# Attention with a gathered expert gate: two sets of row buffers, and the gather for a tile issued one step ahead

**Trace summary.** The page is one execution under the profiler, slowest core; times in us unless marked ns, Lnnn a source line. Parts: engine busy times, 40 slices in busy tenths (PEclk is TensorE's granted clock), DMA queues, the critical chain, the costliest instruction groups (busy, mean ns, idle before and its releaser), DMA issues.

```text
span 4376.2 us, 65137 instructions
## 1 busy us (share of the span) xinstructions
PE 4138.8 (95%) x21938; PEld 3553.4 (81%) x21938; DVE 2434.2 (56%) x4360; ACT 1879.8 (43%) x3872; POOL 938.2 (21%) x1315
## 2 busy tenths in 40 slices
PE   4699999999999999999899998999989999899997
PEld 4588888888889999999788887888878888787885
DVE  7534444343435445544566666666666666766566
ACT  2333333333334444444444455444554444544444
POOL 5200000000000000000333343323333333323333
PEclk9799999999999999999999999999999999999999
DMA  7553333333334444444200022000130001200001
GB/s 261 197 177 115 110 116 114 115 111 105 109 114 158 146 146 146 158 146 146 76 25 10 24 70 86 25 10 24 59 97 11 24 18 62 83 27 25 16 24 63
DMA packets 302630, 388.24 MB, mean 89 GB/s; under 512 B 14096, under 2 KB 205584, under 8 KB 302480
## 3 DMA queue, kind: packets, MB, share of 16 engines
q1 hardware_dynamic: 282080, 331.02, 23.4%
q0 software_dynamic: 11520, 37.76, 2.9%
q10 hardware_dynamic: 8880, 17.56, 1.0%
HBM read 327.76 MB, written 58.53 MB: 88 GB/s over the span
## 4 chain that ended last, share of the span: by engine, by line
PE 41%; DVE 4%; issue 4%; ACT 2%; DMA 1%; POOL 0%; DVEq 0%; ACTq 0%; POOLq 0%; SPq 0%
PE a_ps L1308 9%; PE a_po L1334 8%; PE a_pm L1258 7%; PE a_pm L1351 6%; PE a_ppt L1322 5%; PE a_pm L1273 3%; PE a_ps L1273 1%; PE a_ppt L1284 1%; PE a_ps L1311 1%; DMA a_yg<-expert_out,a_idx 1%; DVE a_nmax L1537 1%; ACT a_wh L1454 1%; DVE a_wl L1573 0%; DVE a_ptl L1549 0%; DVE a_yg L1594 0%
## 5 line engine op out<-in xcount | busy, mean ns | idle before, releaser
L788 PE MATMUL e_up<-e_xth,e_up_hi 128*128 128x512 f32 (+1 forms) x2128 | 764.9, 359 | 4.7 <-DVE e_xtl L879 4.7
L788 PE MATMUL e_up<-e_xtl,e_up_hi 128*128 128x512 f32 (+1 forms) x2128 | 763.6, 359 | 0.0
L788 PE MATMUL e_up<-e_xth,e_up_lo 128*128 128x512 f32 (+1 forms) x2128 | 763.6, 359 | 0.0
L887 DVE TENSOR_TENSOR e_h<-e_up,e_gate 128x512 f32<-128x512 f32 (+1 forms) x266 | 163.8, 616 | 1057.4 <-ACT e_gate L838 1057.4
L838 ACT ACTIVATE e_gate<-e_up 128x512 f32<-128x512 f32 (+1 forms) x266 | 143.1, 538 | 1124.1 <-PE e_up L788 1124.1
L1186 POOL TENSOR_SCALAR a_prob<-a_prob,a_recip 128x896 f32<-128x896 f32 (+7 forms) x512 | 395.8, 785 | 971.4 <-DVE a_recip L1542 970.5
L1549 DVE TENSOR_TENSOR a_ptl<-a_ppt,a_pth 128x512 fp32r<-128x512 f32 x576 | 385.7, 686 | 329.1 <-ACT a_pth L1441 329.1
L1441 ACT ACTIVATE a_pth<-a_ppt 128x512 fp32r<-128x512 f32 x576 | 331.2, 596 | 526.7 <-PE a_ppt L1322 526.7
L1431 ACT ACTIVATE a_prob<-a_ps,a_nmax 128x896 f32<-128x896 f32 (+7 forms) x512 | 379.2, 742 | 293.5 <-DVE a_nmax L1537 293.0
L788 PEld LDWEIGHTS e_up<-e_xth,e_up_hi 128*128 128x128 f32 x2128 | 399.9, 188 | 54.9 <-issue 5.1
L788 PEld LDWEIGHTS e_up<-e_xth,e_up_lo 128*128 128x128 f32 x2128 | 400.0, 188 | 48.9
(11 more groups left out here) (252 smaller groups left out, 8488.2 us busy)
## 6 DMA issues: line engine op xcount, KB each, us to landing
e_raw<-in_L_ffn_w SPq DMA_DIRECT2D x405, 512.0 KB, 3.8
a_raw<-in_L_attn_Wq SPq DMA_DIRECT2D x16, 1024.0 KB, 5.1
a_raw<-in_L_attn_Wo SPq DMA_DIRECT2D x16, 1024.0 KB, 5.7
expert_out<-e_yo ACTq DMA_DIRECT2D x10, 1024.0 KB, 6.1
r_xin<-in_L_attn_x SPq DMA_DIRECT2D x8, 1024.0 KB, 7.6
xn_rows<-r_xn SPq DMA_DIRECT2D x8, 1024.0 KB, 5.3
xt_hi<-r_xth SPq DMA_DIRECT2D x8, 1024.0 KB, 12.8
xt_lo<-r_xtl SPq DMA_DIRECT2D x8, 1024.0 KB, 13.2
```

The lines of the kernel that those rows point to most:

```text
L788: last = nc.tensor.matmul(p_up[m % 2][k][:, 0:n], ws[:, m % ROOM, k, d, :], xs[:, d, 0:blocks * P].rearrange("p (b t) -> p b t", t=P)[:, : ...
```

**Old kernel.**

| what | us |
|---|---|
| time, median of 3 (4382.16 to 4383.41) | 4383.4 |
| the profiled execution's own time | 4377.99 |
| its span in the trace | 4376.2 |
| TensorE busy | 4138.8 (95%) |
| VectorE busy | 2434.2 (56%) |
| ScalarE busy | 1879.8 (43%) |
| GpSimd busy | 938.2 (21%) |

**Computes.**

```python
xn = layernorm(x)
s = attention(xn, Wq, Wk, Wv, Wo)      # causal, 16 heads of 128, 4 kv heads, rotary with a scale
g = silu(moe(xn, gate_w, w1, w2, w3))  # 8 experts of width 1792, the best two of each token, weighted
out = x + s * g
```

**Change tried.** The two row buffers `yg`, the slot numbers `idx`, the weights `wcol` and the x tile `xo` exist twice, and tiles take them in turn. GpSimd issues the gather for tile j+1 at the end of its step for tile j, after the last scaling of probabilities, and that for the first tile of the next batch at the end of a batch's last gating step; the one for the very first tile follows the first rotary sum. A gather waits for the result of the tile two before. SyncE loads the x tile one step ahead too. To make room, the mask that is built at the start lives in a part of `qk`, so GpSimd waits for the mask's rounding before the first rotary sum. The functions that use the buffers take the set by the tile's number; the work itself stays the same.

```diff
@@ -1000,6 +999,7 @@
         rc = sb("a_rc", [P, 5, HD])
         rs = sb("a_rs", [P, 5, HD])
         qk = sb("a_qk", [P, 5, HD])
+        mask = qk[:, 0, :]
         vr = [sb(f"a_vr{n}", [P, HD]) for n in range(2)]
         qth = sb("a_qth", [P, GROUP, P], F32R)
         qtl = sb("a_qtl", [P, GROUP, P], F32R)
...
@@ -1018,10 +1018,10 @@
         acc = sb("a_acc", [P, STEPS, DM])
         pos = sb("a_pos", [P, 2, TILES], I32)
         weight = sb("a_weight", [P, 2, TILES])
-        idx = sb("a_idx", [P, 2], I32)
-        wcol = sb("a_wcol", [P, 2])
-        yg = [sb(f"a_yg{k}", [P, DM]) for k in range(2)]
-        xo = sb("a_xo", [P, DM])
+        idx = [sb(f"a_idx{n}", [P, 2], I32) for n in range(2)]
+        wcol = [sb(f"a_wcol{n}", [P, 2]) for n in range(2)]
+        yg = [[sb(f"a_yg{n}_{k}", [P, DM]) for k in range(2)] for n in range(2)]
+        xo = [sb(f"a_xo{n}", [P, DM]) for n in range(2)]
         p_s = [bank(f"a_ps{n}", 1024) for n in range(2)]
         p_pt = [bank(f"a_ppt{n}") for n in range(2)]
...
@@ -1045,10 +1045,11 @@
         p_turned, p_hi, p_lo, p_used = sem("a_p_turned"), sem("a_p_hi"), sem("a_p_lo"), sem("a_p_used")
         o_hi, o_lo = sem("a_o_hi"), sem("a_o_lo")
         wo_done, acc_added = sem("a_wo_done"), sem("a_acc_added")
-        idx_ready, gathered = sem("a_idx_ready"), sem("a_gathered")
-        xo_loaded, mixed, silu_done, gated, out_ready, out_stored = (
-            sem("a_xo_loaded"), sem("a_mixed"), sem("a_silu_done"), sem("a_gated"), sem("a_out_ready"),
-            sem("a_out_stored"))
+        idx_ready, gathered = sem("a_idx_ready"), [sem(f"a_gathered{n}") for n in range(2)]
+        mixed, silu_done, gated, out_ready = (
+            sem("a_mixed"), sem("a_silu_done"), sem("a_gated"), sem("a_out_ready"))
+        xo_loaded = [sem(f"a_xo_loaded{n}") for n in range(2)]
+        out_stored = [sem(f"a_out_stored{n}") for n in range(2)]
         block = ctx.enter_context(nc.Block())
...
@@ -1118,17 +1119,23 @@
                                   ).then_inc(wo_loaded, 16)
             def load_xo(b, j):
+
+                n = j % 2
+                if not isinstance(b, int) or b * STEPS + j >= 2:
+                    sp.wait_ge(out_stored[n], 16 * (STEPS // 2) * b + 16 * (j // 2))
+                nc.sync.dma_start(xo[n][:, :], x_rows[bass.ds((b * STEPS + j) * P, P), :]).then_inc(xo_loaded[n], 16)
+
+            def store_xo(b, j):
                 c = b * STEPS + j
-                sp.wait_ge(out_stored, 16 * c)
-                nc.sync.dma_start(xo[:, :], x_rows[bass.ds(c * P, P), :]).then_inc(xo_loaded, 16)
                 sp.wait_ge(out_ready, c + 1)
-                nc.sync.dma_start(out_rows[bass.ds(c * P, P), :], xo[:, :]).then_inc(out_stored, 16)
+                nc.sync.dma_start(out_rows[bass.ds(c * P, P), :], xo[j % 2][:, :]).then_inc(out_stored[j % 2], 16)
             load_x(0, 0)
             for i in range(1, STEPS):
                 load_x(0, i)
             nc.sync.dma_start(pos[:, :, :].rearrange("p k t -> p (k t)"), sc.pos).then_inc(tables_loaded, 16)
             nc.sync.dma_start(weight[:, :, :].rearrange("p k t -> p (k t)"), sc.weight).then_inc(tables_loaded, 16)
+            load_xo(0, 0)
             sp.wait_ge(qkv_lo, DC)
             load_wo(0)
             sp.wait_ge(wo_lo, GROUP)
...
@@ -1148,7 +1155,11 @@
                     if not final:
                         sp.wait_ge(kv_projected, count(it, j) + 1)
                         load_x(b + 1, j)
-                    load_xo(b, j)
+                    if j + 1 < STEPS:
+                        load_xo(b, j + 1)
+                    elif not final:
+                        load_xo(b + 1, 0)
+                    store_xo(b, j)
                     if j == 3 and not final:
                         weights(it, True)
                 if not final:
...
@@ -1208,24 +1220,24 @@
                 nc.gpsimd.tensor_tensor(vl[:, i, :], vr[i % 2][:, :], vh[:, i, :].bitcast(F32), ALU.subtract
                                         ).then_inc(v_split, 1)
-            def gather(c):
-
-                pool.wait_ge(out_ready, c)
-                pool.wait_ge(tables_loaded, 32)
+            def gather(b, j, turn):
+
+                c, n = b * STEPS + j, turn % 2
+                if not isinstance(b, int) or c >= 2:
+                    pool.wait_ge(out_ready, c - 1)
+                else:
+                    pool.wait_ge(tables_loaded, 32)
                 close_wait(pool, passed)
-                nc.gpsimd.tensor_copy(idx[:, :], pos[:, :, bass.ds(c, 1)].rearrange("p k o -> p (k o)")).then_inc(idx_ready, 1)
-                nc.gpsimd.tensor_copy(wcol[:, :], weight[:, :, bass.ds(c, 1)].rearrange("p k o -> p (k o)")).then_inc(idx_ready, 1)
+                nc.gpsimd.tensor_copy(idx[n][:, :], pos[:, :, bass.ds(c, 1)].rearrange("p k o -> p (k o)")).then_inc(idx_ready, 1)
+                nc.gpsimd.tensor_copy(wcol[n][:, :], weight[:, :, bass.ds(c, 1)].rearrange("p k o -> p (k o)")).then_inc(idx_ready, 1)
                 pool.wait_ge(idx_ready, 2 * c + 2)
                 close_wait(pool, passed)
                 for k in range(2):
-                    nc.gpsimd.indirect_dma_start(yg[k][:, :], None, sc.y,
-                                                 bass.IndirectOffsetOnAxis(idx[:, k:k + 1], 0)).then_inc(gathered, 16)
+                    nc.gpsimd.indirect_dma_start(yg[n][k][:, :], None, sc.y,
+                                                 bass.IndirectOffsetOnAxis(idx[n][:, k:k + 1], 0)).then_inc(gathered[n], 16)
             def step(it, i, val=True, cur=True, nx=True, wo=True, c=None):
                 nit, ni = after(it, i)
-                if c is not None:
-                    c = c[0] * STEPS + c[1]
-                    gather(c)
                 if cur:
                     norm(it, i, 0)
                     norm(it, i, 1)
...
@@ -1239,10 +1251,19 @@
                 if cur:
                     norm(it, i, 2)
                     norm(it, i, 3)
-
+                if c is not None:
+                    b, j = c
+                    if j + 1 < STEPS:
+                        gather(b, j + 1, j + 1)
+                    elif not isinstance(b, int):
+                        gather(b + 1, 0, 0)
+
+            pool.wait_ge(mask_split, 1)
             add(0, 0)
+            gather(0, 0, 0)
             rounds(pool, step)
-            pool.wait_ge(gathered, 32 * TILES)
+            for n in range(2):
+                pool.wait_ge(gathered[n], 16 * TILES)
         @block.tensor
         def _(pe):
...
@@ -1409,7 +1430,7 @@
             act.wait_ge(ident_done, 2)
             nc.scalar.activation(ident_r[:, :], ident[:, :], ACT.Copy).then_inc(ident_split, 1)
             act.wait_ge(mask_done, 2)
-            nc.scalar.activation(mask_r[:, :], mask[:, :], ACT.Copy).then_inc(mask_split, 1)
+            nc.scalar.activation(mask_r[:, :], mask, ACT.Copy).then_inc(mask_split, 1)
             def keep_v(it, i):
                 t = count(it, i)
...
@@ -1460,9 +1481,10 @@
                     act.wait_ge(wo_loaded, 16 * it + 16)
                 nc.scalar.activation(woh[:, h, :], raw[:, h, 0:DM], ACT.Copy).then_inc(wo_hi, 1)
-            def silu(c):
-                act.wait_ge(mixed, 2 * c + 2)
-                nc.scalar.activation(yg[0][:, :], yg[1][:, :], ACT.Silu).then_inc(silu_done, 1)
+            def silu(b, j):
+                n = j % 2
+                act.wait_ge(mixed, 2 * (b * STEPS + j) + 2)
+                nc.scalar.activation(yg[n][0][:, :], yg[n][1][:, :], ACT.Silu).then_inc(silu_done, 1)
             def step(it, i, val=True, cur=True, nx=True, wo=True, c=None):
                 tiles, plan = slot_plan(i, val, cur, nx, wo)
...
@@ -1578,23 +1600,23 @@
                 nc.vector.tensor_tensor(wol[:, h, :], raw[:, h, 0:DM], woh[:, h, :].bitcast(F32), ALU.subtract
                                         ).then_inc(wo_lo, 1)
-            def mix(c):
-
-                dve.wait_ge(gathered, 32 * c + 32)
-                nc.vector.tensor_scalar(yg[0][:, :], yg[0][:, :], wcol[:, 0:1], None, ALU.mult).then_inc(mixed, 1)
+            def mix(b, j):
+                c, n = b * STEPS + j, j % 2
+                dve.wait_ge(gathered[n], 32 * (STEPS // 2) * b + 32 * (j // 2) + 32)
+                nc.vector.tensor_scalar(yg[n][0][:, :], yg[n][0][:, :], wcol[n][:, 0:1], None, ALU.mult
+                                        ).then_inc(mixed, 1)
                 dve.wait_ge(mixed, 2 * c + 1)
-                nc.vector.scalar_tensor_tensor(out=yg[1][:, :], in0=yg[1][:, :], scalar=wcol[:, 1:2],
-                                               in1=yg[0][:, :], op0=ALU.mult, op1=ALU.add).then_inc(mixed, 1)
+                nc.vector.scalar_tensor_tensor(out=yg[n][1][:, :], in0=yg[n][1][:, :], scalar=wcol[n][:, 1:2],
+                                               in1=yg[n][0][:, :], op0=ALU.mult, op1=ALU.add).then_inc(mixed, 1)
             def gate(b, j):
-
-                c = b * STEPS + j
```

(19 more changed lines are left out.)

**Outcome.** New time over old: 0.9951, so close to no change.

| | before | after |
|---|---|---|
| median (lowest to highest), us | 4383.41 (4382.16 to 4386.41) | 4364.12 (4359.84 to 4366.66) |
| span of the profiled execution, us | 4376.2 | 4360.1 |
| TensorE busy, us | 4138.8 | 4137.9 |
| GpSimd busy, us | 938.2 | 945.5 |

The ratio after to before is 0.9951, with a 95% interval from 0.9939 to 0.9962: 19 us less. TensorE and GpSimd are busy for as long as before to within 8 us; waits went. The two profiled executions lie 16.1 us apart, for the one of the kernel before took 4377.99 us, less than any of the five times above.

What follows compares the result with a forecast made beforehand. TensorE was taken as the busiest engine in each batch's last round, where the change acts. The end's 10.3 us plus the short steps' 10 made about 20 us saved: forecast 4362 us, between 4350 and 4372.

Steps and rivals of the forecast that it cites:

- The end: Last tiles, no attention work left: gather for tile 31 starts where tile 30's did, so one whole turn goes, 10.3 us.
- The short steps: Second query tile of next batch, three times: the 3.4 us gather fits GpSimd's earlier 4.59 us gap; 3.3 us each, estimated.
- The term that was mis-sized: Short step: TensorE waits 1.8 us for ktl, partly from VectorE's late mix; included in 3.3 us per batch, 10 us.
- The way to the other side: Long steps: end-of-step gather delays next scalings, 28 steps lose 1 us each, about 4401 us; chance of slower 0.04.
- The x tile, the numbers at the start: Elsewhere these start earlier without anyone having waited; the gather ahead of the first step falls beside waits for VectorE.

**Why the prediction was right, but for the size of one term.**

The main cause first: the kernel became 19.3 us faster (4383.41 to 4364.12, ratio 0.9951, 95% interval 0.9939 to 0.9962) because GpSimd no longer waits, ahead of a gather, for VectorE to write the tile just before (the gate). With two sets of buffers a gather needs only the tile two before, and it is issued at the end of GpSimd's step, when that has long been written, for all gathers but the last. The wait counted in two places: one turn of the loop at the very end, 9.8 us, and three short steps, 8.1 us, one in each of three batches, on the second query tile of the next batch, where TensorE has little work. Each was undone alone. With the last two gathers waiting as before the kernel took 4370.49 us, and with the gathers back at the head of GpSimd's step 4371.11, where the changed kernel took 4362.73 on the same chip: 7.8 and 8.4 us. Together they are 16.2 of the 17.8 us that the change brought on that chip (4380.57 before); the rest is within what runs spread. Of the 8.4 some 2 us are a lower clock of TensorE, which had cost the kernel before 0.8 (last section).

- **The end.** The prediction said that one whole turn of the loop from gate through gather, landing, mix and SiLU to the next gate, 10.3 us, would go, and that the gather for tile 31 would start where that for tile 30 started. Right: it starts 0.2 us after the gate of tile 29 has ended, and the last two steps shrank from 20.84 to 11.08 us, by 9.8. The missing half a microsecond is in the turn that is left, 11.08 us against 10.51 for the last one before: the two copies, of the slot numbers and the weights, took 0.82 us in all against 0.54, and the rows 4.54 us to land against 4.21.
- **The short steps.** The prediction said that the gather, 3.4 us of GpSimd, would move from ahead of the scalings into the 4.59 us in which GpSimd had stood idle, and that TensorE's wait of 2.5 us for the rotary sum would end, once in each of three batches. Right: that wait fell from 7.4 us in three to 0.2 in one, and with the gather put back at the head of the step, rows still a step ahead, it was 7.4 again.
- **The term that was mis-sized.** In the first of the three batches TensorE waited 1.8 us for ktl, the low half of the turned keys, which VectorE writes. The prediction put a part of that, 0.8 us, down to VectorE's late mix of the gathered rows, and so took 10 us for the three batches. They gave 8.1. In that first batch the mix no longer waits for its rows, but the waits for ktl fell only to 1.3 us, and TensorE's wait for VectorE's rotary products in the step behind grew from 1.1 to 1.4. From gate to gate nothing of the 0.8 is left: that step took 15.2 us as before (15.12, 15.28 and 15.20 us in the three batches, now 15.21, 15.21 and 15.20). ScalarE shows why in the short step: ahead of the SiLU it loads a function table for 1.28 us when the exponentials are done. Before, the late mix held the SiLU up by 0.15 us beyond that load (2687.77 against 2687.62); now the mix ends before the load does, at 2685.32 against 2685.83. Rows that land sooner are of use only where the mix is what comes last.
- **What came on top.** In the third short step of the kernel before, the wait cost more than itself: 15.63 us against 14.8, since TensorE's clock fell behind it (last section). So 8.1 us hold 0.8 that the prediction had not counted; without them the short steps gave 7.3 us, 2.4 each. That the forecast, 4362 us, came so near is in part luck: the two places gave 17.9 us in the traces against the 20 of the sum, 0.8 of them by the clock, and the medians lie 19.3 apart, where the profiled executions lie 16.1.
- **The way to the other side.** The prediction's rival was that in long steps the gather at the end of GpSimd's step would delay the next scalings, 1 us in each of 28 steps. It did not come about: the other gating steps up to tile 29 moved by 0.2 us at most, as GpSimd, with the gather done, still waits 2.0 us or more there for VectorE's reciprocals before it can scale.
- **The x tile, the numbers at the start.** The prediction put both at nothing. Right: with a single x tile the short steps took 12.4 us and the last two 11.2 together, as in the changed kernel to 0.1 us. The gather ahead of the first step delayed the first scalings from 2116.54 to 2120.84, but the next rotary sum started at 2121.61, 0.41 us later than before, of which 0.26 were there when the attention began.

**What to carry to other kernels.**

A second set of buffers was worth here what the released wait held up, not what the transfer takes: by the waits of the kernel before, GpSimd waited for the gate ahead of 28 of the 32 gathers, 164.1 us in all, and four places (the end of the kernel, and a step with little TensorE work in each of three batches) gave 17.9 us and with it nearly all of the gain. Look first at the end of the program, where nothing hides a loop between engines any more, and then for steps in which a helper engine's stand ends in a wait of the engine that bounds the kernel. Which of the two goes, the late data or the blocked engine, is told apart by a kernel that issues the transfer early, but leaves the engine in the old wait: that lost all of the gain in the short steps, so there it was the blocked engine.

**What the runs showed that was not expected.**

**TensorE's clock.** Before, the same wait of 2.46 to 2.48 us for the rotary sum stood in all three short steps. Behind the third the granted clock fell, behind the first two it did not (the first, then the third; start and end us, length; busy us and instructions of TensorE, its weight loads, VectorE, ScalarE, GpSimd; granted clock, DMA share, GB/s):

```profile
2686.00:2688.50 2.50, 2.50 (x13) 2.10 (x14) 1.53 (x3) 2.33 (x5) 1.59 (x5) 1.00 0.00 0
```

```profile
3804.70:3809.00 4.30, 4.28 (x15) 3.61 (x16) 2.62 (x6) 2.91 (x6) 2.18 (x5) 0.60 0.00 0
```

In the third, matmuls of 512 columns took 0.63 us each against 0.39 in the first, the lower and the higher of the two levels, 1.2 and 2.4 GHz, and the step took 0.8 us more. With the gather at the head of the step the clock fell behind the first and the second wait (0.64 and 0.67 in those stretches), and those short steps took 15.84 and 15.58 us against 14.73 for the third, where it stayed at 1.00. So such a wait of TensorE cost 0.8 to 1.1 us more than it lasted in three places of six. In the changed kernel, without the wait, it stayed at 1.00 in all three.

**GpSimd held up by VectorE.** GpSimd's copy of two numbers for each partition takes 0.18 to 0.20 us, but 0.69 and 0.64 in two places of the changed kernel, ahead of tiles 31 and 29. Its end then falls within 0.05 us of the end of an instruction of VectorE: the copy of 4346.58 ends at 4347.27, and the mix's first multiplication (VectorE's timeline) at 4347.22:

```profile
4346.86 0.36 DVE L1606 TENSOR_SCALAR a_yg<-a_yg,a_wcol 128x512 f32<-128x512 f32 x1
```

Where VectorE had nothing to multiply at that point, with the last gathers waiting as before, the copy took 0.19 us. The Trainium skill, "SBUF — State Buffer", section "Who interferes with whom", says that VectorE and GpSimd share a pair of ports as a lock, for which a tensor_scalar of VectorE, or one of its instructions with two inputs in SBUF, can contend with a GpSimd instruction that reads SBUF, and that the one that comes second stands still until the other's instruction is over. The trace agrees with it in that the ends fall together in these two places (ahead of tile 29 it is the product with `acc`, which has two such inputs). Which of the two engines came first it does not settle: ahead of tile 31 the copy's record begins 0.28 us before that of the multiplication. On the chain at the end it costs half a microsecond.

**A gather's record.** The last gather's instruction stands in the trace for 0.95 us (GpSimd's timeline after), but its rows are there only 4.54 us after it began:

```profile
4349.47 0.95 POOL L1236 DMA_INDIRECT a_yg<-expert_out,a_idx  x1 [0.30 <-issue]
```

The Trainium skill, "Perfetto Trace Analysis", section "DMA Instruction — SWDGE (GPSIMD)", says that the record of such a transfer ends when its descriptors have been made, and not when the data has moved; the trace agrees. What a gather costs is read from its landing where its reader waits, and from its record where GpSimd's next instruction waits.
